# Product tiles among the blocks, bank order and a branch in a graph network and LSTM kernel

## The diff under test

Five instead of four tiles of y1 are computed among the blocks. Each is cut in two: two of its four matmuls behind blocks 15, 17, 19, 21 and 23 ("y1 begun"), and two behind blocks 16, 18, 20, 22 and 24, into the same bank. The tail begins with tile 5, in the bank of block 23 (bank 2), "most", "norm" and the first degree row use bank 1, and the later products' banks follow from that. The tail's products behind tile 7 (tiles 8 and 9, the degree rows and the row sizes) move into both arms of the branch, so that TensorE branches ahead of them. One wait moves behind them in the first arm. The run with this input takes the second arm.

```diff
--- before.py
+++ after.py
@@ -346,9 +346,10 @@
                   2: [("xT", t) for t in range(T // 2, T)]}
         for i in range(K * B):
             PIECES.setdefault(3 + i, []).append(("h0", i))
-        EARLY = 4
+        EARLY = 5
         for t in range(EARLY):
-            PIECES.setdefault(NB - 2 * (EARLY - t), []).append(("y1", t))
+            PIECES.setdefault(NB - 2 * (EARLY - t), []).append(("y1 begun", t))
+            PIECES.setdefault(NB - 2 * (EARLY - t) + 1, []).append(("y1", t))
         PIECES = [PIECES.get(n, []) for n in range(NB)]
 
         place = {}
@@ -365,12 +366,14 @@
         for n in range(NB):
             put(("adj", n), n % 3)
             for product in PIECES[n]:
-                put(product, next(later))
-        TAIL = ([("y1", 4), ("most", 0), ("norm", 0)] + [("y1", t) for t in range(5, T)]
+                if product[0] != "y1 begun":
+                    put(product, next(later))
+        TAIL = ([("y1", EARLY), ("most", 0), ("norm", 0)] + [("y1", t) for t in range(EARLY + 1, T)]
                 + [("deg", 0), ("size", 0), ("deg", 1), ("deg", 2)])
         held = [place["y1", t][0] for t in range(EARLY)]
-        spare = [b for b in range(3, BANKS) if b not in held][0]
-        later = itertools.cycle([0, 1, 2] + held)
+        spare = (NB - 3) % 3
+        near = [(NB - 2) % 3, (NB - 1) % 3]
+        later = itertools.cycle(near + held)
         for product in TAIL:
             put(product, next(later) if product[0] in ("y1", "size") or product[1] > 0 else spare)
         AHEAD = 2
@@ -379,7 +382,7 @@
             LAST_STAGES += [("agg2", t)] + [("own2", t + AHEAD)] * (t + AHEAD < T) + [("x2T", t - 1)] * (t > 0)
         Z_FROM = len(LAST_STAGES)
         LAST_STAGES += all_of("z", X_LATE) + [("x2T", T - 1)] + all_of("z", G * B)[X_LATE:]
-        later = itertools.cycle([2, *held[:3], 1, 0, held[3], spare])
+        later = itertools.cycle([near[1], *held[0:4], spare, held[4], near[0]])
         for product in all_of("agg1", K * B) + all_of("y2", T) + [("size", 1)]:
             put(product, next(later))
         later = itertools.cycle([(n - len(LAST_STAGES)) % BANKS for n in range(BANKS)])
@@ -657,13 +660,15 @@
                                              cols[:, k, t * R:(t + 1) * R], ident[:, :])
                 fill(mm, stage, t)
 
-            def through(stage, t, cols, w):
-
-                wait_bank(pe, stage, t)
-                for k in range(K):
+            def through(stage, t, cols, w, ks=range(K)):
+
+                if ks[0] == 0:
+                    wait_bank(pe, stage, t)
+                for k in ks:
                     mm = nc.tensor.matmul(bank(stage, t)[0:R, :], cols[:, k, t * R:(t + 1) * R], w[:, k, :],
                                           start=(k == 0), stop=(k == K - 1))
-                fill(mm, stage, t)
+                if ks[-1] == K - 1:
+                    fill(mm, stage, t)
 
             def row_sizes(layer):
                 wait_bank(pe, "size", layer)
@@ -743,14 +748,16 @@
                         tile_to_columns("xT", i, rows[:, i, :])
                     elif stage == "h0":
                         h0_block(i)
-                    else:
+                    elif stage == "y1 begun":
                         if i == 0:
                             pe.wait_ge(folded11, K)
                             wait_first(pe, "h0", K * B)
-                        through("y1", i, h0T, w11)
-
-
-            for stage, i in TAIL:
+                        through("y1", i, h0T, w11, range(K // 2))
+                    else:
+                        through("y1", i, h0T, w11, range(K // 2, K))
+
+
+            def tail_product(stage, i):
                 if stage == "y1":
                     through("y1", i, h0T, w11)
                 elif stage == "size":
@@ -771,9 +778,12 @@
                     pe.wait_ge(most_ready, 1)
                     wait_bank(pe, "most", 0)
                     fill(nc.tensor.transpose(bank("most", 0)[0:1, 0:R], most_of[0:R, :], ident[0:R, 0:R]), "most", 0)
-                if (stage, i) == ("y1", T - 3):
-                    pe.wait_ge(many_ready, 1)
-                    many = pe.value_load(many_flag[0:1, 0:1], min_val=0, max_val=1)
+
+            before_branch = TAIL.index(("y1", T - 3)) + 1
+            for stage, i in TAIL[:before_branch]:
+                tail_product(stage, i)
+            pe.wait_ge(many_ready, 1)
+            many = pe.value_load(many_flag[0:1, 0:1], min_val=0, max_val=1)
 
             def gather_columns(parts, f, counted_):
 
@@ -828,6 +838,10 @@
                 tile_to_columns("x2T", t, ln_tile[t % 3])
 
             def both_layers(parts, counted_):
+                for stage, i in TAIL[before_branch:]:
+                    tail_product(stage, i)
+                if counted_ == 2:
+                    pe.wait_ge(low_counts, T)
                 for f in range(K):
                     gather_columns(parts, f, counted_)
                     if f > 0:
@@ -848,7 +862,6 @@
                         turn_late(t - 1)
 
             with pe.If(many != 0):
-                pe.wait_ge(low_counts, T)
                 both_layers(4, 2)
             with pe.Else():
                 both_layers(2, 1)
@@ -1058,7 +1071,7 @@
                                      accum_out=block_sums[0:R, n:n + 1]).then_inc(blocks_kept, 1)
                 empty(nc.scalar.copy(counts[:, :, n * DB:(n + 1) * DB], got), "adj", n)
                 for stage, i in PIECES[n]:
-                    if stage == "y1":
+                    if stage in ("y1", "y1 begun"):
                         continue
                     wait_filled(act, stage, i)
                     if stage == "bias":
```

## The computation

```python
def _gcn2_layer(h, h0, src, dst, norm, w1, w2, b, layer):
    beta = float(np.log(LAMBDA / layer + 1.0))
    x = h * norm
    agg = jax.ops.segment_sum(x[src], dst, num_segments=h.shape[0])
    agg = agg * norm
    f = agg * (1.0 - ALPHA)
    f0 = h0 * ALPHA
    rst = (1.0 - beta) * f + beta * (f @ w1) + (1.0 - beta) * f0 + beta * (f0 @ w2) + b
    return jax.nn.relu(rst)
h = feat @ fc_w.T + fc_b            # feat is the layer norm of x
deg = jax.ops.segment_sum(jnp.ones_like(dst, dtype=h.dtype), dst, num_segments=n)
norm = jnp.clip(deg, 1.0, None) ** (-0.5)
res = _gcn2_layer(h, h, src, dst, norm, w1_1, w2_1, b_1, layer=1)
out = _gcn2_layer(res, h, src, dst, norm, w1_2, w2_2, b_2, layer=2)
# x = x + out, then x = x + LSTM(layer norm of x), scanned over the 1250 rows
```

## Baseline

| what | value |
| --- | --- |
| median of 3 runs | 857.13 us |
| time of the profiled execution | 857.99 us |
| span of the profile | 856.2 us |
| TensorE busy | 813.2 us (95%) |
| VectorE busy | 563.0 us (66%) |
| ScalarE busy | 457.0 us (53%) |
| GpSimd busy | 247.7 us (29%) |
| mean granted TensorE clock | 0.992 |
| chain that ended last | TensorE 86%, VectorE 8%, issue 4%, ScalarE 1% |
| line 664 (matmuls of y1 and y2) | 70.6 us busy, 160 of 597 ns |
| line 721 (visits) | 57.8 us busy, 208 of 397 ns |

### Its profile

The page is one execution under the profiler, slowest core; times in us unless marked ns, Lnnn a source line. Parts: engine busy times, 40 slices in busy tenths (PEclk is TensorE's granted clock), DMA queues, the critical chain, the costliest instruction groups (busy, mean ns, idle before and its releaser), DMA issues.

```text
span 856.2 us, 13349 instructions
## 1 busy us (share of the span) xinstructions
PE 813.2 (95%) x4144; PEld 472.1 (55%) x4144; DVE 563.0 (66%) x1060; ACT 457.0 (53%) x941; POOL 247.7 (29%) x410
## 2 busy tenths in 40 slices
PE   4789999899999999999999999999999998999995
PEld 1344534355544444445556476666677775666673
DVE  6976765492022654523333189999995877999995
ACT  7733633410022300135565289999983435888893
POOL 3432210000000000002121156666662223666552
PEclk9999999999999999999999999999999999999998
DMA  9100001000000440111111069000000000000003
GB/s 271 55 1 1 0 1 62 2 1 1 1 0 0 119 126 25 36 38 37 50 49 38 0 298 300 4 1 1 1 2 1 2 1 1 1 1 1 1 2 122
DMA packets 18589, 35.36 MB, mean 41 GB/s; under 512 B 1283, under 2 KB 9663, under 8 KB 18146
## 3 DMA queue, kind: packets, MB, share of 16 engines
q1 hardware_dynamic: 18526, 34.55, 12.4%
HBM read 19.18 MB, written 15.36 MB: 40 GB/s over the span
## 4 chain that ended last, share of the span: by engine, by line
PE 86%; DVE 8%; issue 4%; ACT 1%; DMA 0%; POOLq 0%; POOL 0%; DVEq 0%; SPq 0%
PE ps L953 23%; PE ps L868 16%; PE ps L664 8%; PE ps L899 6%; PE ps L789 5%; PE ps L813 5%; PE ps L721 5%; PE ps L685 4%; PE ps L822 4%; PE ps L798 4%; DVE arena L1513 2%; PE ps L885 2%; PE ps L913 1%; DVE arena L1527 1%; DVE arena L1328 1%
## 5 line engine op out<-in xcount | busy, mean ns | idle before, releaser
L617 POOL TENSOR_TENSOR arena<-arena 128x313 f32<-128x313 f32 (+1 forms) x144 | 109.2, 758 | 499.7 <-ACT arena L1179 413.6
L953 PE MATMUL ps<-arena 128*128 128x313 f16 (+1 forms) x1792 | 248.2, 296 | 2.6 <-ACT ps L1198 1.8
L953 PEld LDWEIGHTS ps<-arena 128*128 128x128 f16 x1792 | 166.7, 97 | 83.9 <-ACT ps L1198 18.4
L1177 ACT ACTIVATE arena<-arena 128x939 f32<-128x939 f32 (+1 forms) x144 | 141.8, 985 | 84.0 <-DVE arena L1500 41.3
L1527 DVE TENSOR_TENSOR_SCAN arena<-arena 128x313 f32<-128x313 f32 (+1 forms) x144 | 149.8, 1040 | 7.2 <-POOL arena L617 7.1
L1513 DVE SCALAR_TENSOR_TENSOR arena<-ps,arena 128x936 f32<-128x936 f32 (+3 forms) x116 | 133.7, 1153 | 11.8 <-PE ps L885 7.8
L868 PE MATMUL ps<-arena 128*128 128x512 f32 (+1 forms) x384 | 134.6, 512 | 0.0
L868 PEld LDWEIGHTS ps<-arena 128*128 128x128 f32 x384 | 72.4, 189 | 61.3 <-issue 61.0
L1327 DVE TENSOR_SCALAR arena<-arena 125x500 bf16<-125x500 int16 x208 | 70.9, 341 | 26.2 <-PE ps L721 24.0
L664 PE MATMUL ps<-arena 128*125 128x512 f32 x160 | 70.6, 597 | 1.7 <-ACT arena L1059 1.3
L1202 ACT ACTIVATE arena<-arena 128x313 f32<-128x313 f32 (+1 forms) x144 | 66.2, 460 | 8.5 <-DVE arena L1527 4.4
(11 more groups left out here) (188 smaller groups left out, 869.9 us busy)
## 6 DMA issues: line engine op xcount, KB each, us to landing
zx_kept<-arena SPq DMA_DIRECT2D x1, 10000.0 KB, 27.9
arena<-in_L_gnn_w SPq DMA_DIRECT2D x4, 1024.0 KB, 12.2
arena<-in_x SPq DMA_DIRECT2D x5, 448.0 KB
x_kept<-arena SPq DMA_DIRECT2D x10, 224.0 KB
arena<-x_kept SPq DMA_DIRECT2D x1, 2240.0 KB
out<-arena SPq DMA_DIRECT2D x5, 448.0 KB
arena<-in_L_ffn_W_f SPq DMA_DIRECT2D x8, 256.0 KB, 2.7
arena<-in_L_ffn_W_i SPq DMA_DIRECT2D x8, 256.0 KB, 3.0
```

Source lines behind the costliest of these rows:

```text
L617: nc.gpsimd.tensor_tensor(g[:, 1, :], g[:, 1, :], g[:, 3, :], ALU.mult).then_inc(ig_ready, 1)
L953: mm = nc.tensor.matmul(ps[:, 4 * (n % 2) + q, 0:w], w_part[part][:, k, q, j * P:(j + 1) * P], oper[sw.source][:, k, a:a + w], start=(part ...
L1177: nc.scalar.activation(g[:, 0:3, :], z[:, 0:3, :], ACT.Sigmoid).then_inc(unit_gated, 1)
```

## A guess before measuring

The prediction took TensorE to set the time where the change acts. Its terms, 3.5 - 0.4 + 1.2 + 2.0 = 6.3 us, were all to reach the end: 850.8 us, with a range of 848.5 to 854.0.

## Measured

The kernel now needs 0.74% less time.

The changed kernel takes 850.80 us (median of four runs, 849.15 to 851.34), the kernel before 857.12 us beside it. The ratio is 0.9926 with a 95% interval of 0.9905 to 0.9946, so the change takes 6.3 us off.

The account below looks back on a forecast made before the run.

Parts of the forecast that it names:

- the prediction's own four terms: Tail 3.5 us, products ahead of "most" -0.4, blocks 1.2, branch 2.0; together 6.3 us off.
- The tail loses one tile, 3.5 us: Tail behind "norm": five tiles take 17.41 us, four about 13.9, so 3.5 us go.
- The products ahead of "most", 0.4 us dearer: Ahead of "most": one and a half tiles, about 5.4 us, replace a 1.26 us bank wait and a 3.70 us tile.
- Block 24 ends 1.2 us earlier because halves fill the gaps: Among the blocks: halves behind every block fill issue gaps, so block 24 ends about 1.2 us earlier despite an extra half.
- The early branch saves 2.0 us: Ahead of the first gather: the jump runs while tile 7's queued matmuls work, saving 2.0 of about 2.3 us.
- All of it should reach the end: Behind the first gather: TensorE is busy almost throughout, so all 6.3 us should reach the end, 850.8 us.

## Afterwards

### Why the prediction was right in size, and where its steps failed

The change was forecast at 850.8 us, 6.3 us off, and measured at 850.80 us against 857.12 us. The main cause is the fifth tile of h times W1: its 3.5 us moved out of the tail, where TensorE was the limit, into time among the blocks in which TensorE lost that much to gaps. The second cause is the early branch, worth 2.1 us at the first gather and 1.8 to 1.95 at the third in the profiled executions.

By the prediction's own four terms the traces give 3.44 - 0.29 + 2.30 + 2.13 = 7.6 us, 1.3 more than the 6.3 forecast. That the median fell on 850.80 is partly luck: the profiled execution of the kernel before was 0.9 us above its median, that of the changed kernel 0.3 below.

**The tail loses one tile, 3.5 us: right.** Four tiles behind the norm products took 13.98 us and five had taken 17.41. That the tile is free among the blocks is shown by two kernels: with four tiles in halves blocks 16 to 24 took 29.28 us, with five 28.99.

**The products ahead of "most", 0.4 us dearer: right, but not by the bank.** From the end of block 24 to the norm products it was 5.90 us, before 5.61. The wait of 1.26 us for ScalarE's copies had gone, yet with the next tile put back into the bank of block 24 it did not return (norm products at 140.95 us in both). The half tile behind block 24 takes 1.8 us and covers the copies. The older bank is worth nothing beside that. It does the work where no half tile stands there: with five whole tiles, tile 5 in the older bank followed block 24 at once, and the norm products began 4.42 us behind the block instead of 5.61.

**Block 24 ends 1.2 us earlier because halves fill the gaps: too small, and the wrong mechanism.** It ends 2.3 us earlier, counted from the end of block 15 (28.99 us for 31.29). With five whole tiles instead of ten halves it ended 30.82 us behind block 15, 1.83 us later, which is just the half tile that now stood ahead of it; the norm products started only 0.35 us later. So the gaps are filled by whole tiles nearly as well. During a whole tile TensorE's sequence runs ahead by nearly as much as the two blocks behind it need (gaps over 0.3 us are left in two blocks of nine); in the kernel before, block 16, with nothing queued ahead of it, took 2.54 us for two visits. What counts is how many tiles are there, and that one stands behind block 15. It keeps the clock up too: in the kernel before the granted clock was 0.57 from 109 to 113 us, in the changed kernel 1.00. A longer fall at this place cost another kernel nothing, as the last section shows, so the gaps are what counts. The Trainium skill, "TensorE: Matmul & The Clock Gate", section "Architectural detail: the array is 16× 32×32, not 1× 128×128", puts TensorE's queue at 64 instructions; that is in line with the trace, where the first block behind a whole tile (eight matmul records and as many weight loads) runs without a gap.

**The early branch saves 2.0 us: right as far as the gather.** Moved ahead of tiles 8 and 9, the branch took the time from the row-size product to the gather from 4.13 to 2.00 us, and it was 3.95 again when only the branch was put back. With the branch alone moved in the kernel before, the tail's 17.41 us stayed 17.41, and the kernel took 855.08 us, ratio 0.9982 (0.9969 to 0.9995), which is 1.5 us off. That the dead time is the loading of far code is argued, not shown. The Trainium skill, "Advanced Engine Details and Errata", section "Control Flow Timing", gives about 108 ns to a compare-and-branch; the 2.1 us of this trace are not that. Its section "ISA Cache" gives a cache line 256 instructions; in the way of the jump lies the first arm, whose first layer alone has 480 matmuls in its gathers, so by that the target lies in another line. No run here changes the distance of the jump.

**"All of it should reach the end": this step failed, and by luck its error was made up.** Left out were two things of 1.4 and 1.6 us. Behind its dead time the kernel before ran 4 us at a granted clock of 0.57, and its two gathers took 22.90 us; without the gap they take 21.48. In return the third gather now waits for VectorE. From the scale on that engine works through its own chain, 31 us almost without a break, and it empties the first bank of the gathers only at 191.4. The chain of waits of the changed kernel shows it, in order of time:

```profile
163.38 1.50 DVE arena L1390 x3
...
168.19 5.72 DVE arena L1395 x4
174.72 7.90 DVE arena L1399 x3
...
183.38 6.56 DVE arena L1403 x9
...
190.76 0.61 DVE arena L1410
```

With three of VectorE's ten subtractions left out the wait is gone and the third gather starts 8.42 us after the own-products instead of 10.04. In the kernel before, VectorE waited 1.76 us for TensorE at this point, so it did not limit:

```profile
197.68 0.69 DVE L1397 TENSOR_TENSOR arena<-ps,arena 128x512 f32<-128x512 f32 x1 [1.76 <-PE ps L798]
```

In the changed kernel TensorE came 8.7 us earlier to the own-products (181.57 us for 190.31), VectorE's chain only 5.2 us earlier (row-size product at 158.09 us for 163.28). The 3.5 us between them are more than VectorE had to spare.

The sum, from the traces: 5.45 us by the tiles up to the size product, 2.13 by the branch, 1.42 by the clock, less 1.62 for VectorE, is 7.4 us up to the third gather. The two profiled executions differ by 7.5 us (857.99 and 850.50), the medians by 6.3. The profile of the changed kernel shows no lower clock behind the norm products; those of the five other kernels that take over its order of the tail do, with 1.7 us in three and 3.4 us in two. Three of the changed kernel's four executions, the profiled one among them, have a mean clock of 0.996 and the fourth has 0.994, so it seems to have met such a fall in one at most; no trace settles it.

The times alone do not show the branch in the changed kernel: with it put back the kernel took 851.11 us, ratio 0.9925, which cannot be told from its own. The 1.8 us are read from landmarks, in an execution whose clock fell at the gather. Without that fall the same landmarks would give an estimate of 3.95 + 21.48 + 8.42 = 33.85 us from the row-size product to the third gather, for 33.52 in the changed kernel. So where the clock happens to stay up, the early branch would be worth 0.3 us here, as VectorE takes the rest.

### What to carry to other kernels

A product is free where an engine goes idle on its own sequence, and dear in a tail where it is the limit: count tiles on each side before asking how finely to cut them. Put a far branch where work is already queued in front of it, and look for the dead time between the moment when an operand is ready and the first instruction behind the branch. After a gain of several microseconds on the busiest engine, ask how much slack the next one had at the first bank that both share; here it was 1.76 us, and 1.6 us of the gain was lost again at that bank. Where the times of a kernel differ by more than the effect looked for, compare starts of records that all kernels share.

### What the runs showed of the hardware

A lower clock need not cost time. With the branch alone moved, TensorE's clock stayed low longer among the blocks than in the kernel before: the first tile took 5.51 us there and 3.89 us before.

```profile
112.34 5.51 PE L664 MATMUL ps<-arena 128*125 128x512 f32 x8
...
117.72 1.42 PE L721 MATMUL ps<-arena 125*128 x6
...
119.03 1.42 PE L721 MATMUL ps<-arena 125*128 x6
```

Yet block 24 ended 31.30 us behind block 15, before 31.29: the visits that followed in block 19 ran without the gaps that they had in the kernel before:

```profile
118.35 0.59 PE L721 MATMUL ps<-arena 125*128 x2 [0.38 <-issue]
119.27 0.60 PE L721 MATMUL ps<-arena 125*128 x2 [0.32 <-issue]
```

That TensorE's sequence had got further ahead in the meantime is the reading of these rows.

In a tail where TensorE is the limit, the same fall costs in full. In or right behind the twenty products of one column each for the norms, the clock fell in the profiles of five of the six kernels with the new order of the tail, and in neither of the two with the old. The 32 records of the four tiles took 13.98 us without it and 15.67, 16.71 or 16.86 us with it. Kernels with the same order of work up to that point, such as the changed one and the one with the other bank, differed in this. The Trainium skill, "TensorE: Matmul & The Clock Gate", section "What's actually happening", says that the moment of such a change depends on where the hardware's own count happens to stand when the matmuls begin, so that it varies from run to run. That is in line with these two, whose starts agree up to 140.95 us.

A short standstill ahead of a gather was followed by a low clock in all three profiles that had one: TensorE waited 2.41, 2.23 and 5.12 us, and the gathers behind took 22.90, 22.97 and 23.16 us. In the five with a wait of 0.27 us they took 21.48 or 21.49.
